# Top-2 expert routing of 31 token tiles, computed in one batch behind the loop instead of once in every tile

## The edit

Inside the loop only the logits are kept: TensorE writes them to spare columns of a memory-read bank, VectorE adds the bias into `lg` for all tiles, and SyncE stores the normed rows to memory. When the last half has been issued, the rows of 31 tiles are loaded back on chip, `choose` and `slots` run on 31 tiles at once (with reductions and comparisons over 31 x 8 elements in place of `max` and `max_index`), TensorE ranks them with two products of 248 columns, a scan adds the counts of earlier tiles, and GpSimd issues 62 scatters between and behind the four chunks of the tail. The last tile is routed as a batch of its own.

```diff
+    x2n_dram = nc.dram_tensor("x1_normed", (T, D), F32, kind="Internal").ap()
...
+        bank_logits = bank_mem[0][:, 4 * DK + C:4 * DK + C + E]
...
+        lg = sb("lg", [P, NT, E])
+        rev_id = sb("rev_id", [P, E])
+        scatter_at = sb("scatter_at", [P, NT, TOPK], U32)
...
+        per_expert = raw[:].rearrange("p s h t -> p (s h t)").rearrange("p (a t e) -> p a t e", a=4, t=NT)
+        ranked = sin_t[:].rearrange("p q t -> p (q t)").rearrange("p (a t e) -> p a t e", a=4, t=NT)
+        per_tile = unit[:].rearrange("p h t -> p (h t)").rearrange("p (a t) -> p a t", t=NT)
+        per_choice = rn[:].rearrange("p h t -> p (h t)").rearrange("p (a t k) -> p a t k", t=NT, k=TOPK)
+        earlier = ranked[:, 3].rearrange("p t e -> p (t e)").rearrange("p (e t) -> p e t", t=NT)
+        rows_back = (tmp[:].rearrange("p a x -> p (a x)").rearrange("p (t d) -> p t d", d=D),
+                     kq[:].rearrange("p r q s t -> p (r q s t)").rearrange("p (t d) -> p t d", d=D))
+        NBACK = NT // 2
...
                 sp.wait_ge(sem("xn2_ready"), since("xn2_ready", n))
+                sp.dma_start(x2n_dram[bass.ds((n - 1) * P, P), :], xn2[:]).then_inc(sem("xn2_out"), 16)
                 load_again(n)
+                sp.wait_ge(sem("xn2_out"), 16 * n)
+                sp.sem_inc(sem("rows_sent"), 1)
+            sp.wait_ge(sem("rows_room"), 1)
+            sp.wait_ge(sem("ke_ready"), 4 * 2 * NT)
+            for b in range(2):
+                n_back = NBACK - b
+                sp.dma_start(rows_back[b][:, 0:n_back], x2n_dram[b * NBACK * P:(b * NBACK + n_back) * P, :].rearrange("(t p) d -> p t d", p=P)
+                             ).then_inc(sem("rows_in"), 16)
             store_sum(NT - 1)
 
 
...
-                def logits(b):
-                    for k in range(KC):
-                        mm = pe.matmul(b[:, 0:E], h2T[:, k, :], wr_sb[:, k, :], start=(k == 0), stop=(k == KC - 1))
-                    return mm
-                to_dve(logits)
-
-            def rank_choices(t):
-                pe.wait_ge(sem("chosen_ready"), t + 1)
+                pe.wait_ge(sem("logits_taken"), since("logits_taken", t))
+                for k in range(KC):
+                    mm = pe.matmul(bank_logits, h2T[:, k, :], wr_sb[:, k, :], start=(k == 0), stop=(k == KC - 1))
+                mm.then_inc(sem("logits_full"), 1)
+
+            def rank_choices(batch, t0, t1):
+                pe.wait_ge(sem("chosen_ready"), batch)
 
                 def ranks(b):
-                    pe.matmul(b[:, 0:E], before, chosen[:, 2, :], start=True, stop=True)
...
                 if hh == 0:
                     columns(n)
+                if hh == 1:
+                    pe.wait_ge(sem("logits_taken"), since("logits_taken", n))
...
-                if hh == 0 and not first:
-                    rank_choices(n - 1)
...
             for c in range(NC):
                 memory_read(2 * NT - 1, 1, c)
+                if c == 0:
+                    rank_choices(1, 0, NT - 1)
                 corrections(2 * NT - 1, 1, c)
                 update_and_outputs(2 * NT - 1, c)
             project_out(NT - 1)
             route(NT - 1)
-            rank_choices(NT - 1)
+            rank_choices(2, NT - 1, NT)
 
...
+            def gaps(batch, t0, t1):
+                act.wait_ge(sem("gap_ready"), batch)
+                act.activation(per_tile[:, 5, t0:t1], per_tile[:, 4, t0:t1], ACT.Exp).then_inc(sem("gap_exp"), 1)
...
+            def take_logits(t):
+
+                dve.wait_ge(sem("logits_full"), t + 1)
+                vec(dve.tensor_tensor(lg[:, bass.ds(t, 1), :].rearrange("p a e -> p (a e)"), bank_logits, br_row[:], ALU.add), "logits_taken", t + 1)
+
+            def choose(t0, t1):
+
+                n_of = t1 - t0
+
+                def over_experts(a):
+                    return a.unsqueeze(2).broadcast_to([P, n_of, E])
+
+                def over_tiles(a):
+                    return a.unsqueeze(1).broadcast_to([P, n_of, E])
+                chosen = [per_expert[:, a, t0:t1] for a in range(3)]
+                left, key = per_expert[:, 3, t0:t1], ranked[:, 0, t0:t1]
+                best = [per_tile[:, a, t0:t1] for a in range(2)]
+                first_of = [per_tile[:, 2 + a, t0:t1] for a in range(2)]
+                logits = lg[:, t0:t1, :]
+                for k, of in enumerate((logits, left)):
+                    if k == 1:
+                        ln(dve.scalar_tensor_tensor(left, chosen[0], -3.0e38, logits, ALU.mult, ALU.add))
+                    ln(dve.tensor_reduce(best[k], of, AX, ALU.max))
+                    ln(dve.tensor_tensor(key, of, over_experts(best[k]), ALU.is_equal))
+                    ln(dve.tensor_tensor(key, key, over_tiles(rev_id[:]), ALU.mult))
+                    ln(dve.tensor_reduce(first_of[k], key, AX, ALU.max))
+                    ln(dve.tensor_tensor(chosen[k], over_tiles(rev_id[:]), over_experts(first_of[k]), ALU.is_equal))
+                vec(dve.tensor_tensor(chosen[2], chosen[0], chosen[1], ALU.add), "chosen_ready", 1 if t0 == 0 else 2)
+                vec(dve.tensor_tensor(per_tile[:, 4, t0:t1], best[1], best[0], ALU.subtract), "gap_ready", 1 if t0 == 0 else 2)
+
...
+            def slots(t0, t1):
+
+                n_of = t1 - t0
+                rank, slot, junk = (ranked[:, a, t0:t1] for a in range(3))
+                at_rank, at_slot, kept, to, dropped, weight = (per_choice[:, a, t0:t1] for a in range(6))
+
+                def over_choices(a):
+                    return a.unsqueeze(2).broadcast_to([P, n_of, TOPK])
+
+                ln(dve.tensor_scalar(per_tile[:, 6, t0:t1], pos0[:, t0:t1], float(P), float(P), ALU.add, ALU.mult))
+                ln(dve.tensor_tensor(dropped, over_choices(per_tile[:, 6, t0:t1]),
+                                     cmat[:, o_id + 2 * E:o_id + 2 * E + TOPK].unsqueeze(1).broadcast_to([P, n_of, TOPK]), ALU.add))
+                if t0 == 0:
+                    ln(dve.memset(earlier[:, :, 0:1], 0.0))
                 b = full()
+                if t0 == 0:
+                    ln(dve.tensor_copy(earlier[:, :, 1:1 + n_of], b[:, NT * E:NT * E + n_of * E].rearrange("p (t e) -> p e t", e=E)))
+                    for a in range(2):
+                        counts = earlier[:, a * E // 2:(a + 1) * E // 2, :].rearrange("p e t -> p (e t)")
+                        ln(dve.tensor_tensor_scan(counts, restart, counts, 0.0, ALU.mult, ALU.add))
+                free(dve.tensor_tensor(rank, b[:, 0:n_of * E].rearrange("p (t e) -> p t e", e=E),
+                                       earlier[:, :, t0:t1].rearrange("p e t -> p t e"), ALU.add))
+                ln(dve.tensor_tensor(slot, rank, expert_id[:, 1, :].unsqueeze(1).broadcast_to([P, n_of, E]), ALU.add))
                 for k in range(TOPK):
+                    for of, into in ((rank, at_rank), (slot, at_slot)):
+                        ln(dve.tensor_tensor(junk, of, per_expert[:, k, t0:t1], ALU.mult))
+                        ln(dve.tensor_reduce(into[:, :, k], junk, AX, ALU.add))
+                ln(dve.tensor_scalar(kept, at_rank, float(CAP), None, ALU.is_lt))
+                ln(dve.tensor_tensor(at_slot, at_slot, kept, ALU.mult))
+                ln(dve.tensor_copy(gather_at[:, t0:t1, :], at_slot))
+                ln(dve.tensor_tensor(to, dropped, kept, ALU.mult))
+                ln(dve.tensor_tensor(to, dropped, to, ALU.subtract))
+                ln(dve.tensor_tensor(to, to, at_slot, ALU.add))
+                vec(dve.tensor_copy(scatter_at[:, t0:t1, :], to), "slots_ready", 1 if t0 == 0 else 2)
+                dve.wait_ge(sem("gap_exp"), 1 if t0 == 0 else 2)
+                gap = per_tile[:, 5, t0:t1]
+                ln(dve.tensor_scalar(per_tile[:, 7, t0:t1], gap, 1.0, None, ALU.add))
+                ln(dve.reciprocal(weight[:, :, 0], per_tile[:, 7, t0:t1]))
+                ln(dve.tensor_tensor(weight[:, :, 1], weight[:, :, 0], gap, ALU.mult))
+                ln(dve.tensor_tensor(gate_w[:, t0:t1, :], weight, kept, ALU.mult))
 
...
+                if last:
+                    dve.sem_inc(sem("rows_room"), 1)
...
-                    meanwhile[12] = [lambda: choose(n - 1)]
+                    meanwhile[12] = [lambda: take_logits(n - 1)]
                 solve(u, hh, first, meanwhile)
-                if hh == 0 and not first:
-                    slots(n - 1)
...
+            choose(0, NT - 1)
             for c in range(NC):
                 right_sides(2 * NT - 1, 1, c)
+                if c == 0:
+                    slots(0, NT - 1)
                 decayed_corrections(2 * NT - 1, 1, c)
                 update_memories(2 * NT - 1, 1, c)
             residual(NT - 1)
             second_norm(NT - 1)
-            choose(NT - 1)
-            slots(NT - 1)
+            take_logits(NT - 1)
+            choose(NT - 1, NT)
+            slots(NT - 1, NT)
...
 
-                pool.wait_ge(sem("slots_ready"), t + 1)
-                pool.wait_ge(sem("slots_cleared"), 16)
```

(68 more changed lines are left out.)

## The computation

```python
logits = xf @ Wr + br                       # (4096, 8)
topv, topi = jax.lax.top_k(logits, 2)
gates = jax.nn.softmax(topv, axis=-1)
cap = int(N * K / E * CAP_FACTOR)           # 1024 rows an expert
sel = jax.nn.one_hot(topi, E).sum(1)
rank = jnp.cumsum(sel, axis=0) - sel        # place of a token in its expert's list
keep = (sel > 0) & (rank < cap)
# token rows go to slot (expert, rank); the expert outputs come back times the gates
```

## Baseline

| | |
|---|---|
| time, median of 3 | 7800.08 us (7797.38 to 7800.09) |
| the profiled execution | 7801.93 us, span 7800.2 us |
| busy, share of the span | PE 59%, VectorE (DVE) 78%, ScalarE (ACT) 42%, GpSimd (POOL) 42% |
| granted TensorE clock, mean | 0.78 |
| 600 to 7000 us (inside the loop) | DVE busy 5422.99 of 6400.00 us |
| logits read in two successive iterations | 3751.2 and 3969.6 us |
| last half's solve ends (its transpose starts at 7144.59, takes 1.89) | 7146.5 us |
| the expert stage's first load of rows | 7202.6 us |

### Its profile

One profiled execution on the slowest core, in us unless ns is written; L12 is line 12 of the kernel. 1 busy time (PEld: TensorE's weight loads), 2 busy tenths in 40 slices (PEclk: granted clock), 3 DMA queues, 4 the chain that ended last, 5 costly groups with the idle time before them and its releaser, 6 DMA issues. The chain is left out here.

```text
span 7800.2 us, 198484 instructions
## 1 busy us (share of the span) xinstructions
PE 4588.7 (59%) x78633; PEld 3930.4 (50%) x78633; DVE 6096.5 (78%) x11133; ACT 3290.5 (42%) x5527; POOL 3286.9 (42%) x2021
## 2 busy tenths in 40 slices
PE   1565556655565555655556555665556555664994
PEld 0455445545455455554455454554555544554662
DVE  5788888888888888888888888888888888886003
ACT  0444444444444444444444444444444444443220
POOL 0544444444444444444443444444444444442003
PEclk6777778777777777877778777877777777887997
DMA  2000000000000000000000000000000000000223
GB/s 76 1 6 5 5 5 4 5 3 5 5 5 5 5 5 4 5 3 5 5 5 5 5 5 4 5 3 5 5 5 5 5 5 5 4 5 30 75 67 97
DMA packets 60165, 99.98 MB, mean 13 GB/s; under 512 B 11297, under 2 KB 48737, under 8 KB 58081
## 3 DMA queue, kind: packets, MB, share of 16 engines
q1 hardware_dynamic: 50784, 61.66, 2.4%
q0 software_dynamic: 8448, 25.18, 1.1%
HBM read 53.25 MB, written 33.55 MB: 11 GB/s over the span
## 5 line engine op out<-in xcount | busy, mean ns | idle before, releaser
L563 PE MATMUL bank<-rhs,te 128*64 128x64 f32 x8192 | 444.6, 267 | 1145.4 <-DVE rhs L1228 795.8
L1483 POOL TENSOR_TENSOR state<-state,gc_end 128x512 f32<-128x512 f32 x512 | 594.0, 1171 | 1122.4 <-PE bank L569 1066.3
L563 PEld LDWEIGHTS bank<-rhs,te 128*64 128x64 f32 x8192 | 371.6, 175 | 1231.1 <-DVE rhs L1228 1183.2
L546 PE MATMUL bank<-state,ke 128*64 128x64 f32 x16384 | 658.9, 248 | 349.9 <-DVE outT L1246 228.4
L546 PEld LDWEIGHTS bank<-state,ke 128*64 128x64 f32 x16384 | 617.4, 161 | 426.6 <-DVE state L1244 243.8
L737 ACT ACTIVATE te<-tt 32x256 f32<-32x256 f32 x1024 | 421.9, 412 | 896.2 <-DVE tt L1212 885.6
L1209 DVE TENSOR_TENSOR last_two<-last_two,prod 128x31 f32<-128x31 f32 (+15 forms) x1984 | 692.5, 349 | 68.1
L582 PE MATMUL last_two<-dvs,kte 128*64 128x64 f32 x16384 | 639.7, 236 | 172.2 <-DVE dvs L1235 172.2
L1207 DVE TENSOR_TENSOR prod<-bd,last_two 128x31 f32<-128x31 f32 (+15 forms) x1984 | 671.0, 338 | 71.7
L779 ACT ACTIVATE ke<-kq 32x512 f32<-32x512 f32 x1024 | 642.8, 628 | 198.3 <-DVE kq L1161 184.6
L582 PEld LDWEIGHTS last_two<-dvs,kte 128*64 128x64 f32 x16384 | 577.0, 150 | 188.2 <-DVE dvs L1235 179.2
(11 more groups left out here) (241 smaller groups left out, 11452.1 us busy)
## 6 DMA issues: line engine op xcount, KB each, us to landing
w_sb<-in_L_ffn_W_dram SPq DMA_DIRECT2D x16, 1024.0 KB, 9.3
expert_rows<-ke SPq DMA_DIRECT2D x1, 8192.0 KB, 21.0
xrows<-expert_rows SPq DMA_DIRECT2D x16, 512.0 KB, 8.3
expert_outputs<-yrow POOLq DMA_DIRECT2D x16, 512.0 KB, 3.4
xt<-_attn_hidden_states_dram SPq DMA_DIRECT2D x32, 128.0 KB, 2.1
xr<-_attn_hidden_states_dram SPq DMA_DIRECT2D x32, 128.0 KB, 2.0
x_after_attention<-xr SPq DMA_DIRECT2D x32, 128.0 KB, 1.7
xo<-x_after_attention SPq DMA_DIRECT2D x32, 128.0 KB, 3.7
```

Source lines behind the costliest of these rows:

```text
L546: mm = pe.matmul(bank_mem[g][s, q % 4 * DK:q % 4 * DK + DK], ke[:, c, r, q, s], state[:, hh * HQ + q, r, :], start=(r == 0), stop=(r == 1))
L563: pe.matmul(bank_mem[g][s, q % 4 * DK:q % 4 * DK + DK], te[:, q, s], rhs[:, q, :], start=True, stop=True)
L1483: pool.tensor_tensor(sv, sv, gc_end[:, vh, 4 * g:4 * g + 4, c].unsqueeze(2).broadcast_to([P, 4, 2 * DK]), ALU.mult).then_inc(sem(f"state_f ...
```

## A guess before measuring

The prediction took VectorE to bound the loop. From 7800 us it subtracted 420 for the loop and added 62 for the longer tail, giving 7442 us, range 7405 to 7490.

## On the chip

Change in run time: -4.7%.

The changed kernel takes 7432.82 us (median of 4, 7431.99 to 7435.17) against 7798.73 us for the kernel before in the same series: 0.9532 of its time, 95% interval 0.9517 to 0.9547. The forecast was 7442 us in a range of 7405 to 7490.

A forecast was written before the change was run, and what follows sets the result against it.

The forecast's parts named there:

- The step that named VectorE as the bound of the loop: In the loop: VectorE bounds it, so the choice's 8.8 us and the 5.1 us behind the solve leave each iteration's time.
- The step that sized the loop: In the loop: about 13.8 us less per iteration, 428 us over 31, taken as 420 for a little waiting that comes back.
- The step that sized the tail: Last solve's end to expert stage: about 115 us plus a few against 56, 62 more, with 64 scatters taking some 88.
- The strongest way to the other side: Tail: 64 scatters serialise at 6.7 us, 429 us instead of 88, total about 7783; chances 0.02 within 0.2%, 0.02 slower.

## Looking back

### Why the prediction was right

**What decided the time.** The routing of each tile ran on VectorE, the engine whose chain sets the loop's time, and 13.65 us of it left each of 31 iterations: 423.2 us. About half of that is not work. Of the 9.0 us that the choice of two experts took, 6.95 were four small instructions waiting for GpSimd's products to end: a cast, two comparisons and a one-element difference took 7.78 us, and 0.83 with GpSimd idle. With nothing but the choice moved from step 12 to step 26 of the solve, where GpSimd is done, the kernel took 7589.05 us, 210.1 less than before. So about half of the loop's gain was in the place, the other half in the instructions: some 1.8 us of unstalled choice and 5.1 us of ranks, slots and gates. The move of the choice costs nothing in the tail (56.0 us, 56.1 before), where the batch costs 58.9 us: beside a kernel with the choice well placed, the whole batch earns 156.2 us (7589.05 to 7432.82), beside the kernel before 365.9.

**The step that named VectorE as the bound of the loop, with all that leaves it coming out of the time.** Right. The period of an iteration fell by 13.68 us where the two blocks lost 8.79 and 5.07, 13.86 in all. With the old ranks, slots and gates put back as extra work the time rose by 200.0 us, with the old choice by 316.1. Both rose by more than the blocks' own 149 and 276 us, so VectorE's time counts at least in full. Why they rose by more than that is open in part (below).

**The step that sized the loop: 13.8 us an iteration, 428 in all, of which 8 would come back as waiting.** The rate was right to 0.15 us. The prediction took the 9.0 us of the choice as a block from the trace and did not ask why seven 8-wide operations last that long. The sum is right without that, but the cause is missing, and with it the fact that half of the loop's gain was to be had by moving one line. Of the 430 us that 31 times 13.86 make, 423.2 went away, so some 6 us came back as waiting, near the 8 that were allowed. ScalarE kept 9.23 of its 14.19 us of idle time before it expands the inverse, so it did not take over as the bound.

**The step that sized the tail: 62 us longer, with 64 scatters at 1.39 us each as the gathers of the last stage.** Measured 58.9, and the total is nearer than its parts. The choice and the slots ahead of the first scatter took 17.9 us (6723.3 to 6741.2), where 17 were forecast. The scatters went out at 1.27 us each, 86.3 us with GpSimd's other work between them from first to last start, where 95 were allowed. From the last scatter's start to the expert stage's first load were 10.8 us, where 6 had been put for the landing and the block's end, though the kernel before took 10.7 for it. The two misses, 9 us too much and 5 too little, cancel in part, and that is luck. With the 62 scatters of 31 tiles left out the tail was 65.9 us, 49.1 less; 5 of these lie behind the last scatter. The other 9.8 of the 58.9 us are the batches on VectorE, which held up the last tile's logits by 14.1 us, less 4.3 us behind these logits.

**The strongest way to the other side: scatters landing one behind another at 6.7 us.** It did not happen. Their landings took 2.4 us in the median and 3.5 at most, while they were issued each 1.27 us, so about two were under way at once. The 6.7 us was the slowest of the gathers before, and no typical landing: their median was 3.5.

**What was left out:** the stages behind the tail ended 4.4 us sooner, for which no cause was sought.

The Trainium skill states a lock that fits these four instructions (SBUF — State Buffer, section Who interferes with whom): VectorE and GpSimd share a pair of ports to the on-chip memory (SBUF), copies, casts and scalar operations can take it in their two-port modes, a two-input operation with both inputs there takes its read side against a GpSimd instruction that reads, and whichever comes second is blocked until the first has ended. This case agrees. The cast ended within 0.02 us of GpSimd's product, the two-input difference within 0.01 us, and the solve's products and subtractions, which have one input in the accumulation memory (PSUM), kept their 0.42 us while GpSimd worked. A two-input sum that started in the 0.08 us between two products took 0.17 us.

### What to carry to other kernels

When a small instruction on the critical engine lasts ten times what its size asks for, put its end beside the ends on GpSimd before anything is restructured: here a cast, scalar comparisons and a difference with both inputs in SBUF were cheap only away from GpSimd's products, and moving them to another point of the same chain gave half of the loop's gain at no price. Per-tile bookkeeping of 8-wide operations costs 0.2 us an instruction here, so a batch behind the loop turned 31 times 5 us into one block of about 10; what can't be batched, here a scatter per tile and choice, came back as a queue at the end at its issue rate. Price that queue by the same operation elsewhere in the trace (the gathers' 1.39 us stood for 1.27), and what follows it by the same rows before the change (10.7 us for 10.8).

### What the runs showed of the hardware

- Four of the small instructions beside GpSimd's back-to-back products each lasted until a product ended: 1.68 us for a cast, 1.74 for a difference of single elements, 4.36 for a pair of comparisons, against 0.17, 0.16 and 0.50. In the same block a search for an index took 0.16 us beside a product, and a sum that started between two products 0.17.
- 62 indirect stores of 128 rows, issued without waiting for each other, went out each 1.27 us and landed in 2.4 us. The load of 4 MB in two transfers ran at 286 to 359 GB/s beside the solve, whose steps of 247 elements kept their 0.41 us.
- Seven or 23 small operations added to the loop cost about 40 and 50 us beyond their own time. With the seven of the old choice it was in the start-up of the iteration (98.5 to 132.0 us in all), for which no cause is known. With the 23 of the old ranks, slots and gates it was in waits for TensorE and ScalarE (59 us more). Those for ScalarE were long where the granted clock ahead of them was lower: 2.2 us behind a stretch at 1.00, 3.6 us behind one at 0.83.
